# Plain fp32 products for the first G and the D of the first two shared tiles, and table operations moved between multiplications

**Profile.** The page is one execution under the profiler, slowest core; times in us unless marked ns, Lnnn a source line. Parts: engine busy times, 40 slices in busy tenths (PEclk is TensorE's granted clock), DMA queues, the critical chain, the costliest instruction groups (busy, mean ns, idle before and its releaser), DMA issues.

```text
span 258.0 us, 5227 instructions
## 1 busy us (share of the span) xinstructions
PE 251.5 (97%) x1226; PEld 210.6 (82%) x1226; DVE 228.0 (88%) x408; ACT 181.3 (70%) x334; POOL 151.8 (59%) x461
## 2 busy tenths in 40 slices
PE   7799999999999999999999999999999999999995
PEld 7578898989888888888888888888888878888874
DVE  4987879898989898989999999999997898989892
ACT  5874867777777777777877776778766556666652
POOL 1859673585959676762754566445200999999000
PEclk9979999999999999999999999999999999999999
DMA  6816030343333333333432133312000001111112
GB/s 209 304 38 244 7 123 29 111 135 129 135 115 140 116 141 139 105 126 147 147 125 47 76 122 122 122 37 85 1 0 4 0 0 44 41 41 42 41 43 81
DMA packets 7186, 23.95 MB, mean 93 GB/s; under 512 B 1152, under 2 KB 1920, under 8 KB 7168
## 3 DMA queue, kind: packets, MB, share of 16 engines
q1 hardware_dynamic: 7024, 23.50, 26.3%
q10 hardware_dynamic: 144, 0.26, 0.3%
HBM read 21.66 MB, written 2.10 MB: 92 GB/s over the span
## 4 chain that ended last, share of the span: by engine, by line
PE 95%; DVE 3%; ACT 1%; issue 0%; ACTq 0%
PE D L358 10%; PE U L358 10%; PE U L360 9%; PE U L359 9%; PE D L359 9%; PE D L360 9%; PE G L359 9%; PE G L358 9%; PE G L360 9%; PE OB L469 2%; PE OB L358 1%; PE OB L360 1%; PE OB L359 1%; PE HB L358 1%; PE HB L360 1%; PE HB L359 1%
## 5 line engine op out<-in xcount | busy, mean ns | idle before, releaser
L594 ACT ACTIVATE g<-G 128x512 f32<-128x512 f32 (+1 forms) x106 | 62.7, 592 | 45.4 <-PE G L360 26.8
L1100 POOL CAST xg<-x_hl 128x64 fp32r x249 | 68.2, 325 | 33.3 <-issue 29.8
L873 DVE TENSOR_TENSOR g<-g,U 128x512 f32<-128x512 f32 (+1 forms) x94 | 63.5, 675 | 14.9 <-PE U L360 9.2
L859 DVE TENSOR_TENSOR a_lo<-g,a_hi 128x512 fp32r<-128x512 f32 (+1 forms) x97 | 67.9, 700 | 0.0
L580 ACT ACTIVATE a_hi<-g 128x512 fp32r<-128x512 f32 (+1 forms) x97 | 59.7, 616 | 0.7 <-DVE g L1004 0.7
L1150 POOL TENSOR_TENSOR w_raw<-y 128x32 f32 x128 | 39.1, 343 | 16.8 <-DVE y L887 16.8
L853 DVE TENSOR_TENSOR w_lo<-w_raw,w_hi 128x512 fp32r<-128x512 f32 x62 | 44.0, 709 | 0.0
L574 ACT ACTIVATE w_hi<-w_raw 128x512 fp32r<-128x512 f32 x69 | 43.0, 623 | 0.0
L358 PE MATMUL D<-a_hi,w_hi 128*128 128x512 f32 (+2 forms) x92 | 33.3, 362 | 0.0
L359 PE MATMUL D<-a_lo,w_hi 128*128 128x512 f32 (+2 forms) x92 | 32.5, 354 | 0.0
L360 PE MATMUL D<-a_hi,w_lo 128*128 128x512 f32 (+2 forms) x92 | 32.4, 352 | 0.0
(11 more groups left out here) (185 smaller groups left out, 506.5 us busy)
## 6 DMA issues: line engine op xcount, KB each, us to landing
w_raw<-skill_w SPq DMA_DIRECT2D x23, 768.0 KB, 4.3
acc<-xT SPq DMA_DIRECT2D x8, 256.0 KB, 6.1
out_dram<-w_raw SPq DMA_DIRECT2D x7, 256.0 KB, 2.0
w_raw<-shared_w SPq DMA_DIRECT2D x2, 256.0 KB, 4.3
w_raw<-shared_w ACTq DMA_DIRECT2D x1, 256.0 KB, 2.8
cond_er<-condT SPq DMA_DIRECT2D x16, 4.0 KB
out_dram<-w_raw SPq DMA_DIRECT2D x2, 128.0 KB, 1.7
const_sb<-const SPq DMA_DIRECT2D x1, 213.0 KB, 6.3
```

The source lines that it names most:

```text
L594: act.activation(g[(ring + j) % NB][:, 0:w], G[j % 2][:, 0:w], ACT.Gelu_apprx_tanh).then_inc(gelu_done, 1)
L859: dve.tensor_tensor(a_lo[a][:, 0:w], U[q % 2][:] if early else g[a][:, 0:w], a_hi[a][:, 0:w].bitcast(f32), ALU.subtract).then_inc(alo_done, 1)
L873: dve.tensor_tensor(U[j % 2][:] if early else g[a][:, 0:w], g[a][:, 0:w], U[j % 2][:, 0:w], ALU.mult).then_inc(mul_done, 1)
L1100: last = pool.tensor_copy(x[:, :, i * S:(i + 1) * S], x_hl[:, :, ds(row[i], S)])
```

**Old kernel.**

| what | before |
|---|---|
| median of 3 runs (lowest to highest) | 259.74 us (259.59 to 259.87) |
| the profiled execution's own time, its span | 259.8 us, 258.0 us |
| PE busy (matmul) | 251.5 us, 97% |
| DVE, ACT, POOL busy | 228.0 (88%), 181.3 (70%), 151.8 us (59%) |
| chain that ended last | PE 95%, DVE 3%, ACT 1% |
| warm-up products L469, 10 of 128x128, 20 records | 1.48 to 6.11 us |
| first shared product after them, to the end of its third matmul | 6.11 to 7.03 us |
| granted TensorE clock, 12 to 14, 14 to 16, 20 to 24 us | 0.77, 0.50, 1.00 |
| loads of expert weights, 23 of 768 KB, issue to landing | 4.3 us median |

**Reference program.**

```python
def _gemma_mlp(x, gate_w, up_w, down_w):        # H = 128, I = 512
    g = x @ gate_w ; u = x @ up_w
    return (gelu(g, approximate=True) * u) @ down_w

rw = softmax(cond_8)                            # B = 128 rows, E = 8 experts
w, sel = top_k(rw, 2) ; w = w / w.sum(-1, keepdims=True)
w = scale * w + (1.0 - scale) * stop_gradient(w)
moe = sum over e of dense_w[:, e] * _gemma_mlp(x, gate[e], up[e], down[e])
x = x + moe + _gemma_mlp(x, shared_gate, shared_up, shared_down)   # x: 128 x 32 x 128, fp32
x = x + (x @ W_base.T + b_base) + 2.0 * lora(x, cond_8, As, Bs)
```

**Patch.** The very first G product and the eight D products of tiles 0 and 1 take unsplit fp32 operands. For these tiles the split of a into a_hi (ScalarE) and a_lo (VectorE) goes, and D reads the raw shared weights, so that the second expert's load waits for the second tile's D. Three fewer warm-up products run. The small VectorE operations of the tables stand in pieces behind each multiplication; the splits of x, of the shared weights and the table products move to other places in their engines' order; the small scratch moves from bank D0 to bank HB; w_slot is copied by ScalarE.

```diff
-WARM = 10
+WARM = 7
@@ sync
             sp.wait_ge(sh_hi_done, NC)
             for k in range(NC):
                 sp.wait_ge(sh_lo_done[k], 1)
+            sp.wait_ge(down_done, PLAIN)
             fetch(FIRST + 1, 1)
@@ tensor
+            def plain_down(q):
+                v, j = q // NB, q % NB
+                if q == 0:
+                    pe.wait_ge(shared_in[2], 16)
+                pe.wait_ge(mul_done, q + 1)
+                last = pe.matmul(D[1 - v][:], w_raw[1][:, GU + j * H:GU + (j + 1) * H], g[j][:],
+                                 start=j == 0, stop=j == NB - 1)
+                if j == NB - 1:
+                    last.then_inc(down_done, 1)
+            def plain_unit(v, after_step=()):
...
+                    if q == 0:
+                        pe.wait_ge(shared_in[0], 16)
+                        pe.wait_ge(x0_in, 16)
+                        pe.matmul(G[0][:], w_raw[1][:, gate], acc[:, 0:N], start=True, stop=True).then_inc(gate_done, 1)
...
+                    if q >= 2:
+                        plain_down(q - 2)
...
-            unit(0, 1, "s", None, 0, t=0, after_gate=count_products)
+            plain_unit(0, [(1, count_products)])
             pe.wait_ge(x_hi_done, 2)
             pe.wait_ge(x_lo_done, 1)
-            unit(1, 0, "s", "s", 0, t=1, after_step=[(2, table_products, ())])
+            plain_unit(1)
             pe.wait_ge(x_hi_done, 3)
             pe.wait_ge(x_lo_done, 2)
-            unit(2, 1, "s", "s", 0, t=2)
+            unit(2, 1, "s", "s", 0, t=2, after_step=[(0, table_products, ())])
@@ scalar
-            unit(0, 1, ring=0, between=[((t - 1) // 2, split_x, (t,)) for t in range(1, TILES)])
-            unit(1, 0, ring=0, between=[(3, tables, ())])
-            unit(2, 1, ring=0, nxt=True)
+            plain_gelu(0)
+            split_shared(1)
+            plain_gelu(1)
+            split_x(1)
+            plain_gelu(2)
+            split_x(2)
+            split_x(3)
+            plain_gelu(3)
...
+            plain_gelu(7)
+            split_shared(2)
+            unit(2, 1, ring=0, nxt=True, between=[(1, tables, ())])
@@ vector
-            unit(0, 1, ring=0, between=[(0, keep_halves, ()), (0, number_fulls, ()), (1, compare_units, ()),
-                                         (2, name_experts, ()), (3, place_rows, ())])
-            unit(1, 0, ring=0, between=[(2, finish_shared, (0, 1, 0))])
+            plain_multiply(0)
+            normal_weights()
+            plain_multiply(1)
+            shorten_largest()
+            plain_multiply(2)
+            count_units()
+            plain_multiply(3)
+            keep_halves()
+            plain_multiply(4)
+            number_fulls()
+            plain_multiply(5)
+            compare_units()
+            name_experts()
+            plain_multiply(6)
+            place_rows()
+            plain_multiply(7)
+            finish_shared(0, 1, 0)
@@ gpsimd
             for t in range(1, MARK):
                 split_x(t)
-            mark_slots()
+            repeat_weights()
             for t in range(MARK, TILES):
                 split_x(t)
+            mark_slots()
+            split_shared(2)
```

More of the change, by code:

```diff
@@ L61 @@
 LATE = FIRST + MIXED
+LAST = NB - 1
+PLAIN = 2
+SKIP = NB * PLAIN
 GU = 2 * I
@@ L150, in moe_lora_kernel @@
         expsum = sb("expsum", [P, 2])
-        gelu_unused = sb("gelu_unused", [P, 1])
+        unused = sb("unused", [P, 2])
         probs = sb("probs", [P, E])
@@ L195, in moe_lora_kernel @@
         POS = N - 3 * E * E
-        small = [D[0][:, k * E:(k + 1) * E] for k in range(E)]
+        small = [HB[:, (k + 2) * E:(k + 3) * E] for k in range(E)]
         ceil_count, odd_before, past_rest, start_again, at_full, apart, place, owner = small
-        tri = D[0][:, E * E:2 * E * E].rearrange("p (e f) -> p e f", f=E)
-        numbers, by_size, rank, length, to_nine = (D[0][:, (2 * E + k) * E:(2 * E + k + 1) * E] for k in range(5))
+        tri = HB[:, (2 + E) * E:(2 + 2 * E) * E].rearrange("p (e f) -> p e f", f=E)
+        numbers, by_size, rank, length, to_nine = (
+            HB[:, (2 + 2 * E + k) * E:(3 + 2 * E + k) * E] for k in range(5))
         cond_in, const_in, const_rest_in = sem("cond_in"), sem("const_in"), sem("const_rest_in")
@@ L210, in moe_lora_kernel @@
         expert_ready, slots_ready = sem("expert_ready"), sem("slots_ready")
-        tables_done, tables_ready = sem("tables_done"), sem("tables_ready")
+        tables_done, tables_ready, w_slot_ready = sem("tables_done"), sem("tables_ready"), sem("w_slot_ready")
         sh_hi_done, sh_lo_done = sem("sh_hi_done"), [sem(f"sh_lo{k}_done") for k in range(NC)]
@@ L276, in splits @@
                 return [(0, 0, 2), (1, 1, 0), (2, 1, 1), (3, 1, 2)]
+            if kind == "s":
+                return [(1, 1, 0), (2, 1, 1), (3, 1, 2)]
             return [(0, 1, 0), (1, 1, 1), (2, 1, 2)]
@@ L287, in first_slot, with lows @@
             return (v - LATE + HALF) * RT
+        def lows(q):
+            return q + 1 - SKIP
         def half(r):
@@ L369, in down @@
                         pe.wait_ge(half_down_lo_done if kind == "h" else full_down_lo_done, number(v, kind))
-                    elif isinstance(v, int) and v == 0:
+                    elif isinstance(v, int) and v == PLAIN:
+                        pe.wait_ge(sh_hi_done, NC)
                         pe.wait_ge(sh_lo_done[2], 1)
-                    elif isinstance(v, int) and v == 1:
-                        pe.wait_ge(slots_ready, 1)
-                pe.wait_ge(alo_done, first_step(v, kind) + j + 1)
+                pe.wait_ge(alo_done, lows(first_step(v, kind) + j))
                 blocks, n = NB // steps_of(kind), rows(kind) * S
@@ L385, in down @@
                     last.then_inc(down_done, 1)
[L387 to L395, removed]
@@ L397, in unit @@
-            def unit(v, par, this, before, ring, t=None, buf=None, after_step=(), after_gate=None):
+            def plain_down(q):
[7 more added lines that the diff above has]
+                    last.then_inc(down_done, 1)
@@ new lines, in plain_unit @@
+            def plain_unit(v, after_step=()):
+                x = (x_hl[:, 0, v * N:(v + 1) * N], x_hl[:, 1, v * N:(v + 1) * N])
+                for j in range(NB):
+                    q = NB * v + j
+                    gate, up = (slice((2 * j + k) * P, (2 * j + k + 1) * P) for k in range(2))
+                    if q >= 2:
+                        pe.wait_ge(gelu_done, q - 1)
+                    if q == 0:
+                        pe.wait_ge(shared_in[0], 16)
+                        pe.wait_ge(x0_in, 16)
+                        pe.matmul(G[0][:], w_raw[1][:, gate], acc[:, 0:N], start=True, stop=True).then_inc(gate_done, 1)
+                        pe.wait_ge(sh_hi_done, 1)
+                        pe.wait_ge(x_hi_done, 1)
+                        pe.matmul(U[0][:], sh_hi[:, up], x[0], start=True, stop=False)
+                        pe.wait_ge(sh_lo_done[0], 1)
+                        pe.matmul(U[0][:], sh_lo[:, up], x[0], start=False, stop=False)
+                        pe.wait_ge(x0_lo_done, 1)
+                        pe.matmul(U[0][:], sh_hi[:, up], x[1], start=False, stop=True).then_inc(up_done, 1)
+                    elif q == 2:
+                        pe.wait_ge(sh_hi_done, 2)
+                        pe.wait_ge(mul_done, q - 1)
+                        for bank, c in ((G[0], gate), (U[0], up)):
+                            pe.matmul(bank[:], sh_hi[:, c], x[0], start=True, stop=False)
+                            pe.matmul(bank[:], sh_hi[:, c], x[1], start=False, stop=False)
+                        pe.wait_ge(sh_lo_done[1], 1)
+                        pe.matmul(G[0][:], sh_lo[:, gate], x[0], start=False, stop=True).then_inc(gate_done, 1)
+                        pe.matmul(U[0][:], sh_lo[:, up], x[0], start=False, stop=True).then_inc(up_done, 1)
+                    else:
+                        product(G[j % 2][:], (sh_hi[:, gate], sh_lo[:, gate]), x, True, True).then_inc(gate_done, 1)
+                        if q >= 2:
+                            pe.wait_ge(mul_done, q - 1)
+                        product(U[j % 2][:], (sh_hi[:, up], sh_lo[:, up]), x, True, True).then_inc(up_done, 1)
+                    if q >= 2:
+                        plain_down(q - 2)
+                    for k, f in after_step:
+                        if k == j:
+                            f()
@@ L402, in unit @@
+            def unit(v, par, this, before, ring, t=None, buf=None, after_step=()):
                 w = (sh_hi, sh_lo) if this == "s" else (w_hi[par], w_lo[par])
@@ L413, in unit @@
                     q = first_step(v, this) + j
-                    first = isinstance(v, int) and q < 2
                     if blocks * j % 2 == 0 and this != "s":
                         pe.wait_ge(gate_up_lo_done, 2 * r + 1 + blocks * j // 2)
[L418 to L424, removed]
+                    pe.wait_ge(gelu_done, q - 1)
+                    for i in range(blocks):
```

(136 more changed lines are left out.)

**Predicted.** TensorE (97% busy) bounds the kernel; -3.8, -0.7 and +1.4 give a lead of about 3.1 us, lost at the third expert's weights (+0.2), then +1.8 for the clock: 261.6 us predicted, range 258.6 to 263.2.

**Effect.** The kernel now needs 1.6% more time.

| what | before | after |
|---|---|---|
| median (lowest to highest), 4 runs each | 259.66 us (259.04 to 259.87) | 263.68 us (263.12 to 264.69) |
| ratio to before, 95% interval | | 1.0164 [1.0134, 1.0195] |
| the profiled execution's own time, its span | 259.8 us, 258.0 us | 263.2 us, 261.4 us |
| first product of the first expert unit starts | 35.07 us | 31.72 us |
| third expert's load issued | 34.70 us | 41.20 us |

The changed kernel is 4.0 us slower by the medians and 3.4 us by the two spans. The page after shows three lines that have no like before: a share of SyncE's queue (SPq) and of DMA in the chain that ended last, an idle of ScalarE that a load of expert weights ended, and an idle of TensorE that a_lo ended.

What follows compares the result with a forecast made beforehand.

Steps and rivals of the forecast that it cites:

- the place at which TensorE takes up work again: TensorE, after waiting for the third expert's late weights: the lead of about 3.1 us is gone, net +0.2 us.
- the fall of the clock, put at +1.8: TensorE, after its idle of about 3.3 us: the clock falls once more, +1.8 us.
- The wait for a_lo and the fall of the clock after it: Tile 0's U on TensorE: the 1.90 us wait and some 1.9 us of slow matmuls both go, -3.8 us.
- The 0.7 us estimated for the earlier start: Start of TensorE's work: three fewer warm-up products and a G without splits start it earlier, an estimated -0.7 us.
- A plain fp32 product of 512 columns: D products on TensorE: 0.87 us against 0.69 for three split ones, +1.4 us for eight D.
- The second expert's load would wait for tile 1's last D: SyncE's queue: the second expert's load waits until near 27.7 us, where it was issued by 18.8 before.
- the sixteen small loads would push the third expert's load to 40.3 us: SyncE's queue: the third expert's load moves from 34.70 to about 40.3 us, landing 4.3 us later, near 44.6.
- TensorE would stand idle about 3.3 us: TensorE, behind ScalarE's late gelu and a_hi: idle about 3.3 us, the lead is gone, +0.2 us.
- The strongest way to the other side: ScalarE's and VectorE's slack takes up most of the weights' wait, the lead stays: 257.2 us; chance of faster 0.2.

**Why the prediction had the direction and the mechanism right and the time too low.**

The main cause of the slower time is that the third expert's weights come late, because SyncE issues in order and an earlier load now waits. The load of the second expert's weights overwrites the raw shared weights, and the change makes two readers of that buffer late: GpSimd's split of their last third, which ends at 25.13 us instead of 10.19, and the second tile's D, which now reads them raw and ends at 27.77 us. All loads behind wait as well, and the third expert's weights land about 5 us after ScalarE wants them. With the wait for D alone put into the kernel before, the time went from 259.70 to 266.02 us; with both waits kept in the changed kernel but the LoRA, bias and sixteen small loads moved ahead of them, the time went from 263.68 to 256.55 us. The wait for D was not taken out of the changed kernel by itself: it ended last, but by the trace GpSimd's split alone would have held the load to 2.64 us before the end of that D.

Two terms of the forecast's sum were too small: the place at which TensorE takes up work again, put at +0.2 us, and the fall of the clock, put at +1.8. The steps one by one:

- **The wait for a_lo and the fall of the clock after it would go, and the expert units start 3.1 us earlier.** Right: the first expert unit's first product started at 31.72 us instead of 35.07, 3.35 us earlier, and the granted clock was 1.00 in every stretch from 0 to 44 us of the changed kernel's trace. The 0.7 us estimated for the earlier start, for which no row was named, was low: the third G product started at 8.46 us instead of 9.63, 1.17 earlier.
- **A plain fp32 product of 512 columns takes 0.87 us against 0.69 for three split ones.** Right: two records of one such product took 0.87 us in the changed kernel's trace.
- **The second expert's load would wait for tile 1's last D, near 27.7 us, and the sixteen small loads would push the third expert's load to 40.3 us.** Right in kind, too early in size, and the wait for GpSimd's split, which the D outlasted, was not seen. From 27.7 us the 11.7 us of small loads lead to 39.4; the other 0.9 us up to 40.3 had no row. The D ended at 27.77 us, but SyncE then took 0.81 us to read the expert's number and begin the issue (28.58), and after the last small load (39.78) another 1.42 us to enter its loop and read the next number, so that the load went out at 41.20, 13.43 us after the D and not 12.6. In the kernel before, the second of these pieces lay in the 4.2 us between the last small load (30.46) and the third expert's load (34.70), at the end of which SyncE waited 2.8 us for the buffer. The Trainium skill, DMA: Bandwidth & Descriptors, section "Anatomy of one DMA — SWDGE (gpsimd) path", says of the DMA engines that they do not wait on semaphores, and that any such wait happens on the issuing sequencer before dispatch; the section is on DMAs that GpSimd issues. SyncE's timeline agrees for SyncE's loads: nothing it issues later passes the load that waits, and the load of LoRA's weights begins at 28.96 us, 0.04 us after the second expert's load is issued.
- **TensorE would stand idle about 3.3 us, a net +0.2.** This step failed in size, by the same delay: TensorE was idle for 3.83 us, and the D behind it started 0.80 us later than before (47.78 against 46.98).
- **The clock would fall once more, +1.8.** This is the step that missed most. It fell, but the same thirty matmuls took 6.80 us instead of 4.24, so the fall cost 2.56 us. I had taken the price from the early stretch of the kernel before, about 1.9 us; here the matmuls stayed at the lower rate from 47.78 to about 53.3 us, which is longer (12.38 to about 16.5 there). A product of 512 columns took 0.43 us at a granted clock of 0.50, and 0.23 at 1.00. The Trainium skill, TensorE: Matmul & The Clock Gate, section "Wait — 56ns, not 53.3ns?", has 426.7 ns from start to start for 512 columns at 1.2 GHz and 215.7 at 2.4; the trace agrees at the lower level and shows some 0.23 us, a little more, at the upper one.

Net, the forecast had a loss of 1.9 us; its two terms come to 2.0 and so to 261.7 us, not 261.6. The measured terms are +0.80 for the place where TensorE takes up work again and +2.56 for the clock, 3.36 us by the traces; added to the 259.66 us of the kernel before, that is 263.0. The medians differ by 4.0 us, with the changed kernel's four runs spread over 1.6 us, and the time of 263.68 us lies 0.5 us above the range. Where the last 0.7 us come from isn't settled, since only one run of the changed kernel, of 263.2 us, has a trace.

The strongest way to the other side that the prediction named, slack of ScalarE and VectorE that takes up most of the wait, did not come true. The wait stood on ScalarE in front of the gelu and a_hi that the next D needs (45.71 and 46.19 us), and of its 5.00 us TensorE was spared only 1.17 (3.83 us idle). With four of the sixteen small loads issued early, the wait of ScalarE was 2.71 us and TensorE's idle 1.55 us, so the slack took up 1.16 us there too.

**What to carry to other kernels.**

When a product starts to read a raw buffer, or a reader of the buffer moves to a later place, look for the load that overwrites it: the wait moves onto the queue that issues the load, and everything behind it in that queue is late too, also loads that have nothing to do with the buffer. Put loads without conditions ahead of the first load with one; here that turned a loss of 4.0 us into a gain of 3.15 us. An idle of TensorE is to be priced with what may follow at the lower clock: here 3.83 us of idle brought 2.56 us more.

**What the runs showed of the hardware that was not expected.**

Whether the clock falls after a short idle differs, by the mean granted clock, from run to run of the same kernel; only profiled runs show where it falls. In twelve runs of the kernel before, eight had a mean clock of 0.993 and took 259.58 to 260.33 us; four had 1.000 and took 258.87 to 259.05. The kernel before with the wait for the second tile's D put in alone had an idle of 1.93 us at 12.37 us, where the kernel before has one of 1.90, and there the clock stayed at 1.00 in its trace (14 to 16 us, granted clock third from the end; 0.50 in the kernel before):

```profile
14.00:16.00 2.00, 2.00 (x11) 1.62 (x10) 1.93 (x5) 2.00 (x6) 2.00 (x2) 1.00 0.00 0
```

In that trace the first expert unit started at 34.31 us, only 0.76 us earlier than in the trace with the fall, and TensorE had further small waits for a_lo (0.18 us at 16.95). So, with the rest of the kernel before as it was, the fall of the clock at the early place was worth some 0.8 to 0.9 us, not the 1.9 us that a count of slow matmuls gives; the small waits take up part of what is left. Of nine runs of the changed kernel with four of the sixteen small loads issued early, where the trace has an idle of 1.55 us, eight took 258.14 to 259.15 us at a mean clock of 1.00 and one 260.78 us at 0.993.

A small load of 4 KB held SyncE for 0.56 us of issue, and one of 768 KB for 0.34 us. The sixteen together took 9.87 us of the queue for 64 KB.
